# Mixture of experts in an early-fusion kernel: first weights of two experts over all 128 partitions, bias as exact bf16 parts, masked inputs

### What does this kernel compute?

```python
dispatch_w = softmax(logits, axis=-1)            # over the tokens
combine_w = softmax(logits, axis=-2)             # over the experts
y = einsum('btd,bst->bsd', xn, dispatch_w)       # one input of 192 values for each expert and sample
y = einsum('sio,bsi->bso', fc1_weight, y) + fc1_bias      # (64, 192, 768)
y = gelu(y, approximate=False)
y = einsum('sio,bsi->bso', fc2_weight, y) + fc2_bias      # (64, 768, 192)
out = einsum('bsd,bst->btd', y, combine_w)
h = h + out
```

### What was edited?

1. **First weights.** The first 128 of an expert's 192 rows lie on 128 partitions, for both experts of a pair by one DMA of 128 x 2 x 768. The last 64 rows of the even expert lie on partitions 0 to 63 and those of the odd expert on 64 to 127, by two DMAs of 64 x 768. The second weights of a pair come by one DMA in place of two.
2. **Inputs.** `y_all` has 128 partitions. PE makes it by three multiplications 128 wide and six 64 wide; these put the last 64 values of every expert on both halves of the partitions. DVE, and no longer ACT, takes it from PSUM, and multiplies with a mask `kinds` that clears the half that belongs to the other expert of the pair. With zeros there, one multiplication over 128 partitions takes the right expert's rows.
3. **Bias.** The first bias is no longer a row of each weight load. It is loaded once, twice over, split by DVE into three bf16 parts whose sum is exact, and added by eight bf16 multiplications with a picking matrix in each `up`, ahead of the wait for the weights.
4. **Prologue.** DVE scales the first layout. `window_done` is raised after each of the nine steps, and PE's first embedding waits for them one by one.

The core of the diff:

```diff
-                            for c in range(2):
-                                for t, (t0, nt) in enumerate(TTILES):
-                                    mm = pe.matmul(ps[0:HALF, BK5, NS * c:NS * (c + 1)],
-                                                   z[0:nt, t, c:D:2], disp[0:nt, t, :],
-                                                   start=(t == 0), stop=(t == 2))
+                            for t, (t0, nt) in enumerate(TTILES):
+                                pe.matmul(ps[:, BK5, 0:NS], z[0:nt, t, 0:128], disp[0:nt, t, :], start=(t == 0), stop=(t == 2))
+                            for t, (t0, nt) in enumerate(TTILES):
+                                for j in range(2):
+                                    mm = pe.matmul(ps[NS * j:NS * (j + 1), BK5, NS:2 * NS], z[0:nt, t, 128:D], disp[0:nt, t, :],
+                                                   start=(t == 0), stop=(t == 2), skip_group_check=True)
...
-                        act.wait_ge(first_read, 1)
-                        act.wait_ge(gains_in, 16 * TAP_PIECES)
-                        for q in range(WIN2):
-                            last = fn(spread[0][:, q], spread[0][:, q], ACT.Copy, scale=tap(gains, 0, q))
-                        last.then_inc(first_scaled, 1)
...
-                            if moe and h == 11:
-                                ym_mm.wait(act, b - 1)
-                                fn(y_all[0:HALF, :, :, bass.ds(b - 1, 1)],
-                                   ps[0:HALF, BK5, 0:2 * NS].rearrange("p (c s o) -> p c s o", c=2, o=1), ACT.Copy
-                                   ).then_inc(ym_ready.sem, 1)
...
-                        dve.wait_ge(first_scaled, 1)
+                        dve.wait_ge(first_read, 1)
                         dve.wait_ge(gains_in, 16 * TAP_PIECES)
+                        for q in range(WIN2):
+                            dve.tensor_scalar(window_w[:, q, 0:D], window_w[:, q, 0:D], tap(gains, 0, q), None, ALU.mult)
...
+                        if moe:
+
+                            ym_mm.wait(dve, b - 1)
+                            dve.tensor_tensor(y_all[:, :, :, bass.ds(b - 1, 1)],
+                                              ps[:, BK5, 0:2 * NS].rearrange("p (c s o) -> p c s o", c=2, o=1),
+                                              kinds[:].unsqueeze(3), ALU.mult).then_inc(ym_ready.sem, 1)
...
+                    sp.dma_start(w1[p][:, 0:2], fc1[2 * n:2 * n + 2, 0:128].rearrange("j p f -> p j f")).then_inc(w1_in[p], 16)
                     for j in range(2):
-                        s = 2 * n + j
-                        sp.dma_start(w1[2 * p + j][0:HALF], fc1[s].rearrange("(p c) f -> p c f", c=2)).then_inc(w1_in[p], 16)
-                        sp.dma_start(w1[2 * p + j][HALF:HALF + 1, 0, :].rearrange("o (a f) -> o a f", a=16),
-                                     b1[s:s + 1].rearrange("o (a f) -> o a f", a=16)).then_inc(w1_in[p], 16)
+                        sp.dma_start(w1[p][NS * j:NS * (j + 1), 2], fc1[2 * n + j, 128:D]).then_inc(w1_in[p], 16)
...
+                for j in range(2):
+                    sp.dma_start(hidden[0][NS * j:NS * (j + 1)], b1).then_inc(b1_in, 16)
...
+                        for rows, bias_part in ((128, b1_high), (NS, b1_low)):
+                            for j in range(2):
+                                s = 2 * n + j
+                                pe.matmul(ps[B * j:B * (j + 1), bank + h, 0:FH], pick[0:rows, s:s + 1].broadcast_to((rows, B)),
+                                          bias_part[:, cols], start=(rows == 128), stop=False, skip_group_check=True)
+                    pe.wait_ge(w1_in[p], 48 * (n // PAIRS + 1))
...
+                                mm = pe.matmul(ps[B * j:B * (j + 1), bank + h, 0:FH], y_all[:, c, 2 * n + j, :],
+                                               w1[p][:, 2 * c + j * (1 - c), cols], start=False, stop=(c == 1),
```

More of the change, by code:

```diff
@@ L419, in embed @@
                         half, q = divmod(n, WIN2)
+                        if b == 0 and half == 0:
+                            pe.wait_ge(window_done, q + 1)
                         mm = pe.matmul(ps[0:TILE, BK7, half * (D + 1):(half + 1) * (D + 1)],
@@ L899, in prepare @@
                         dve.memset(neg_half[:], -0.5)
+                        dve.memset(kinds[:], 1.0)
                         dve.memset(eps[:], EPS)
@@ L908, in prepare @@
                         dve.memset(kst[0][SINK_ROW:MAX_ROW], 0.0)
+                        for j in range(2):
+                            dve.memset(kinds[NS * j:NS * (j + 1), 1, 1 - j:NS:2], 0.0)
                         dve.memset(xt[HALF:HALF + 1, 0, 1:KEYS], 1.0)
@@ L941, in prepare @@
                                                             in1=window_w[:, q, 0:D], op0=ALU.mult, op1=ALU.add)
-                        last.then_inc(window_done, 1)
+                            last.then_inc(window_done, 1)
                         dve.wait_ge(const_in, 16 * 9)
@@ L1189, in prepare @@
                         pool.memset(yt[HALF:HALF + 1, 0], 1.0)
-                        pool.memset(y_all[HALF:HALF + 1, 0], 1.0)
                         pool.drain().then_inc(pool_prepared, 1)
@@ L1210, in early_fusion_kernel @@
             w1_in, w2_in, o_out = sems("w1_in", PAIRS), sems("w2_in", PAIRS), sems("o_out", PAIRS)
+            b1_in, b1_split = (work.enter_context(nc.semaphore(n)) for n in ("b1_in", "b1_split"))
             b2_in, up_mm, gelu_ready, turn_mm, turned, down_mm, pair_ready = (work.enter_context(nc.semaphore(n)) for n in (
@@ L1278, in up @@
                     p, bank = n % PAIRS, 2 * (n % 2)
-                    pe.wait_ge(w1_in[p], 64 * (n // PAIRS + 1))
+                    if n == 0:
+                        pe.wait_ge(b1_split, 1)
                     if n >= 2:
@@ L1282, in up @@
                     for h in range(2):
+                        cols = slice(FH * h, FH * (h + 1))
+                        for rows, bias_part in ((128, b1_high), (NS, b1_low)):
+                            for j in range(2):
+                                s = 2 * n + j
+                                pe.matmul(ps[B * j:B * (j + 1), bank + h, 0:FH], pick[0:rows, s:s + 1].broadcast_to((rows, B)),
+                                          bias_part[:, cols], start=(rows == 128), stop=False, skip_group_check=True)
+                    pe.wait_ge(w1_in[p], 48 * (n // PAIRS + 1))
+                    for h in range(2):
+                        cols = slice(FH * h, FH * (h + 1))
                         for c in range(2):
-                            kk = HALF + 1 - c
                             for j in range(2):
-                                mm = pe.matmul(ps[B * j:B * (j + 1), bank + h, 0:FH], y_all[0:kk, c, 2 * n + j, :],
-                                               w1[2 * p + j][0:kk, c, FH * h:FH * (h + 1)], start=(c == 0), stop=(c == 1),
+                                mm = pe.matmul(ps[B * j:B * (j + 1), bank + h, 0:FH], y_all[:, c, 2 * n + j, :],
+                                               w1[p][:, 2 * c + j * (1 - c), cols], start=False, stop=(c == 1),
                                                skip_group_check=True)
@@ L1313, in down @@
                             mm = pe.matmul(ps[B * j:B * (j + 1), 6 + n % 2, 0:D], act_t[n % 2][:, c, B * j:B * (j + 1)],
-                                           w2[2 * p + j][:, c, :], start=False, stop=(c == FC - 1), skip_group_check=True)
+                                           w2[p][:, j, D * c:D * (c + 1)], start=False, stop=(c == FC - 1), skip_group_check=True)
                     mm.then_inc(down_mm, 1)
@@ L1340, in load_down @@
                     p = n % PAIRS
-                    for j in range(2):
-                        act.dma_start(w2[2 * p + j][:], fc2[2 * n + j].rearrange("(p c) d -> p c d", c=FC)).then_inc(w2_in[p], 16)
+                    act.dma_start(w2[p][:], fc2[2 * n:2 * n + 2].rearrange("j (p c) d -> p j (c d)", c=FC)).then_inc(w2_in[p], 16)
                 for n in range(PAIRS):
@@ L1387, in take_out @@
                     dve.tensor_copy(pair_out[n % PAIRS][:], ps[:, 6 + n % 2, 0:D]).then_inc(pair_ready, 1)
+                for j in range(2):
+                    dve.tensor_copy(pick[NS * j:NS * (j + 1)], ident[NS * j:NS * (j + 1), NS * j:NS * (j + 1)])
+                dve.wait_ge(b1_in, 32)
+                dve.tensor_copy(b1_high[:], hidden[0][:])
+                dve.drain()
+                dve.tensor_tensor(hidden[1][:], hidden[0][:], b1_high[:], ALU.subtract)
+                dve.drain()
+                dve.tensor_copy(b1_high[NS:128], hidden[1][NS:128])
+                dve.tensor_copy(b1_low[:], hidden[1][0:NS])
+                dve.drain()
+                dve.tensor_tensor(hidden[1][0:NS], hidden[1][0:NS], b1_low[:], ALU.subtract)
+                dve.drain()
+                dve.tensor_copy(b1_low[:], hidden[1][0:NS]).then_inc(b1_split, 1)
                 for n in range(NPAIR + 1):
```

15 lines of the change are left out of this document (9 added, 6 removed).

### Where does the old version spend its time?

One profiled execution on the slowest core, in us unless ns is written; L12 is line 12 of the kernel. 1 busy time (PEld: TensorE's weight loads), 2 busy tenths in 40 slices (PEclk: granted clock), 3 DMA queues, 4 the chain that ended last, 5 costly groups with the idle time before them and its releaser, 6 DMA issues. The chain is left out here.

```text
span 3037.2 us, 71306 instructions
## 1 busy us (share of the span) xinstructions
PE 2758.8 (91%) x24694; PEld 1986.3 (65%) x24694; DVE 1705.4 (56%) x7747; ACT 1606.9 (53%) x3254; POOL 1063.6 (35%) x1879
## 2 busy tenths in 40 slices
PE   5899999999999999999999999999999997688856
PEld 4577777777777777777777777777777765344423
DVE  5366666666666666666666666666666664111133
ACT  1466666666666666666666666666666653100000
POOL 3344444444444444444444444444444441000000
PEclk8899999999999999999999999999999997788877
DMA  3333333333333333333333333333333321899989
GB/s 95 81 95 95 95 95 95 95 95 95 91 96 94 93 95 94 94 93 94 94 92 95 93 93 94 94 94 93 94 91 90 93 76 31 227 274 279 275 218 303
DMA packets 367349, 354.75 MB, mean 117 GB/s; under 512 B 31660, under 2 KB 338541, under 8 KB 366990
## 3 DMA queue, kind: packets, MB, share of 16 engines
q1 hardware_dynamic: 329478, 292.45, 35.6%
q10 hardware_dynamic: 37512, 57.74, 6.3%
HBM read 193.84 MB, written 40.30 MB: 77 GB/s over the span
## 5 line engine op out<-in xcount | busy, mean ns | idle before, releaser
L983 DVE CUSTOM_DVE_ANT_0 ps<-ps,late 128x325 f32<-128x325 f32 (+2 forms) x2304 | 748.4, 395 | 7.6 <-PE ps L463 4.0
L705 ACT ACTIVATE prob<-ps 128x590 f32<-128x590 f32 x768 | 501.6, 661 | 186.1 <-PE ps L486 171.7
L420 PE MATMUL ps<-window_w,xp 108*98 108x193 f32 x2304 | 500.9, 336 | 3.3 <-DVE window_w L940 3.3
L463 PE MATMUL ps<-kst,qst 99*128 99x325 bf16 (+2 forms) x2304 | 330.4, 253 | 38.0 <-DVE negmax L983 31.5
L1167 POOL TENSOR_TENSOR rot<-by 96x324 f32<-96x324 f32 x128 | 111.6, 872 | 686.7 <-DVE by L1078 686.7
L420 PEld LDWEIGHTS ps<-window_w,xp 108*98 108x98 f32 x2304 | 338.2, 166 | 6.8 <-issue 4.2
L661 PE MATMUL ps<-xt,wqk 97*96 97x324 f32 (+1 forms) x1024 | 320.2, 445 | 1.7 <-ACT xt L705 1.7
L463 PEld LDWEIGHTS ps<-kst,qst 99*128 99x128 bf16 (+1 forms) x2304 | 199.4, 106 | 183.4 <-DVE negmax L983 136.5
L983 DVE DVE_READ_ACCUMULATOR2_ANT negmax<- 128x1 f32 (+1 forms) x2304 | 315.9, 137 | 0.0
L502 PE MATMUL ps<-prob,vaug 128*32 128x324 f32 (+2 forms) x4608 | 286.0, 340 | 0.0
L1065 DVE RECIPROCAL rden<-ps 98x12 f32<-98x12 f32 (+1 forms) x192 | 43.3, 226 | 385.7 <-PE ps L680 385.7
(11 more groups left out here) (195 smaller groups left out, 5632.7 us busy)
## 6 DMA issues: line engine op xcount, KB each, us to landing
xw<-in_x_dram SPq DMA_DIRECT2D x384, 189.0 KB
qst<-part SPq DMA_DIRECT2D x768, 60.8 KB
kst<-part SPq DMA_DIRECT2D x768, 60.8 KB
w<-in_L_ffn_fc_weight_dram SPq DMA_DIRECT2D x64, 576.0 KB
w<-in_L_ffn_fc_weight_dram ACTq DMA_DIRECT2D x64, 576.0 KB, 10.9
h_held<-h_new SPq DMA_DIRECT2D x64, 288.0 KB, 3.7
residual_image<-h SPq DMA_DIRECT2D x64, 147.0 KB
h_i<-residual_image SPq DMA_DIRECT2D x16, 588.0 KB
```

The lines of the kernel that those rows point to most:

```text
L420: mm = pe.matmul(ps[0:TILE, BK7, half * (D + 1):(half + 1) * (D + 1)], xp[:, q, TILE * half:TILE * (half + 1)], window_w[:, q, :], start=( ...
L463: mm = pe.matmul(ps[0:nq, bk, col:col + keys], qst[i][0:MAX_ROW, h, q0:q0 + nq], kst[i][0:MAX_ROW, h, 0:keys], start=True, stop=True)
L705: return nc.scalar.activation(out_, in_, f, **kw)
L983: last = dve.tensor_tensor_reduce(out=ps[0:nq, bk, col:col + keys], in0=ps[0:nq, bk, col:col + keys], in1=late[0:nq, gone:gone + keys], sc ...
```

### What were the times without the change?

| | |
|---|---|
| median of 3 runs | 3040.28 us (3039.4 to 3050.72) |
| profiled execution, own time | 3038.94 us |
| its span, first to last instruction | 3037.2 us |
| lies outside the span | 1.7 us |
| mean granted TensorE clock | 0.956 of full |
| PE busy | 2758.8 us (91%) |
| PE weight loads | 1986.3 us (65%) |
| DVE busy | 1705.4 us (56%) |
| ACT busy | 1606.9 us (53%) |
| GpSimd busy | 1063.6 us (35%) |
| DMA, whole span | 354.75 MB, mean 117 GB/s |

### What was expected?

The prediction took DMA engines to bound the experts' stage and PE the batches. Terms -37 (first weights), +1.5 (start), +6 (expert inputs) and -7.6 (prologue) sum to -37.1, giving 3003 us; range 2970 to 3034.

### Did it help?

Run time went down by 1.1%.

| | us | ratio to before, 95% interval |
|---|---|---|
| before | 3039.9 (median, beside the changed kernel) | |
| changed | 3009.3 (3002.3 to 3014.1, four runs) | 0.9889 [0.9859, 0.9919] |
| changed, timed again | 3006.8 (six runs) | 0.9887 [0.9855, 0.9918] |

The change makes the kernel 1.1% faster, by 31 to 34 us; the forecast was 37 (3003). The profiled execution took 3002.3 us, with a span of 3000.5, so it stands at the quick end of its runs. The interval of the ratio, 0.9859 to 0.9919, is a gain of 25 to 43 us; the forecast lies inside it.

The account below looks back on a forecast made before the run.

Parts of the forecast that it names:

- First weights (-37, and +1.5 for the start): Experts' stage: loads over 128 partitions reach 312 GB/s, gaining 37 us; bias loads ahead of them cost 1.5 us.
- 1.0 us per pair, hidden (round 7.2 < 8.2): Each `up`: bias multiplications cost 1.0 us, but PE's 7.2 us round hides within 8.2 us of loads per pair.
- +1.5, first `up` 12 us after the first load: Experts' start: bias loads ahead of first weights cost 1.5 us; first `up` 12 us after SP's first load, DVE's split hidden.
- +6, 0.1 us for the change of width on either side: Expert inputs in 64 batches: pieces cost 1.04 us as before, plus 0.1 us for width changes, +6 us in all.
- the series rival: Expert inputs in batches: narrow 64-wide multiplications run one after another, +34 us in place of +6, 3031 us; chance 0.10.
- Prologue, -7.6: Prologue: DVE's scaling brings additions 4.9 us earlier, and waiting for one correction, not nine, saves 2.7 us; -7.6 us together.
- the bound of -11: Prologue: largest gain considered, 11 us, if DVE's nine scalings need not wait for GpSimd's memset.
- PE is the bound: Experts' stage: loads get so cheap that PE sets the time; stage 248 us, kernel 2989 us; chance 0.25.
- The loads get no cheaper: Experts' first weights: price per byte depends on row length or position, not partitions; kernel 3040 us; chance 0.10.
- Half-width loads are slow: Experts' 64-partition loads, 12.6 MB, run at 113 GB/s, making the kernel slower, +40 us, 3080 us; chance 0.05.
- its estimate of 6.3 us for both kernels: Experts' first weights: 27.2 GB/s per port gives 6.3 us a pair before, and 4.5 plus 1.8 us after.

Follow-up runs that it names:

- stage_only: The kernel before with only the new experts' stage (first weights over 128 partitions, one second-weights load per pair, bf16 bias): 3004.1 us, ratio 0.9881.
- bias_early: The changed kernel with SP issuing the two first-bias loads behind its last batch, into their own tile, not at the experts' start: 3005.7 us, ratio 0.9879.
- pro_only: The kernel before with only the prologue's part of the change (DVE scales the first layout, first embedding waits piece by piece): 3031.3 us, ratio 0.9965.
- full_width: The changed kernel with all first weights of a pair loaded by one transfer over 128 partitions, rows landing at wrong places: 2988.6 us, ratio 0.9823.
- the last version: The changed kernel with last-third weights copied in DRAM for one full-width load, bias loaded behind SP's last batch, low bias part zero-padded to 128 rows: 2975.6 us, 0.9781.

### Why the prediction came out right, and where it was off

**First weights (-37, and +1.5 for the start).** Right in size: `stage_only` gives -36 by its ratio and -37 by the medians, where the two terms make -35.5. The rate came nearly as forecast, 306 GB/s where it said 312. But the place was off. The stage itself gave 25.4 us, it took 271.7 where I said about 260, and I wrote that the mixing isn't touched: a third of the gain (12.2 of 37.6 us) appears there. That the two errors cancel is luck. As I read the traces, PE became the bound in most of the stage, and the transfers ran ahead of it: 81.1 MB had gone by 2860, 7.5 us before the last `down` ended, where 82.1 MB before had gone by 2895, 3 us after it. So the mixing's first loads and the experts' last store stood behind less: in the chain this store takes 8.5 us in place of 14.8. That accounts for most of the 8.0 us that PE waits less; the other 4 us of the mixing I didn't trace. The whole that the transfers set is the experts and the mixing together, 442.3 us before and 404.7 after.

**Bias, "1.0 us per pair, hidden (round 7.2 < 8.2)".** The size is right (1.0 to 1.1), the cover isn't: leaving the bias out gave 8.5 us, far from the 0 that I gave it and from the 32 that it would be without any cover. A mean of 8.2 us of transfers for a pair hid that they come at uneven distances: PE waits 15 us in 7 waits and runs without a wait in between. The measured 306 GB/s and 37 us contain this cost, so the total came right without this term being right.

**Start of the experts, "+1.5, first `up` 12 us after the first load".** Wrong as to when: 16.8 us, since the bias lands only 7.7 us after its issue, with ACT's loads beside it, and both the splitting and the weights come behind. That it costs little is borne out: `bias_early` undid 5.6 us of it and gained 1, within the spread. My sum for it (1.4 us of transfer) isn't the reason.

**Expert inputs, "+6, 0.1 us for the change of width on either side".** This is the term that was mis-sized most. A wide piece costs 0.111 us and a narrow pair 0.058, as forecast, and pairs load together; the series rival is out. But the group costs 0.27 us over before and not 0.1. That would be 17 us in 64 batches; by the mean periods 11 to 15 came through, and 12.3 timed alone. Before there was one change of width, from the 32-wide pieces ahead to L641, which is as wide as L523 behind it; now there are three, and the two new ones cost about 0.15 us each, of which the shorter pieces give 0.02 back. My 0.1 had no row behind it. The copy on DVE cost nothing that can be seen: the period grew by 0.17 to 0.24 us, no more than PE's group did.

**Prologue, -7.6.** Measured alone -10.2 (6 to 15), near the bound of -11; in the changed kernel's trace -10.3, in the trace of `pro_only` -6.2, where the memset of `y_all` is still there. The two steps came as forecast: the additions moved by 5.2 (forecast 4.9), the embedding by 8.7 (7.6). What I left out is the clock. The granted clock of TensorE was 0.50 in the stretch of the first embedding before, and 1.00 after:

```profile
57.90:63.20 5.30, 5.30 (x16) 4.37 (x16) 2.50 (x15) 1.48 (x1) 0.00 (x0) 0.50 0.02 1
```

```profile
49.20:52.00 2.80, 2.79 (x16) 2.43 (x16) 2.80 (x12) 0.30 (x1) 0.00 (x0) 1.00 0.48 136
```

That is 1.2 and 2.4 GHz, with an idle time of 3.31 us and of 0.60 us on PE just ahead, and it gave 2.6 us, and 0.5 in L438 behind it; 1.4 of this PE lost again, waiting for ACT's square: in all -10.3 where the second half of the embedding begins (64.83 before, 54.53 after). And the scalings didn't wait for GpSimd's memset before they started, as I had put it; the first started at 28.16 and was held for its length:

```profile
L925 DVE TENSOR_SCALAR window_w<-window_w,h 108x192 f32<-108x192 f32 x1 | 3.5, 3466 | 0.0
```

```profile
L925 DVE TENSOR_SCALAR window_w<-window_w,h 108x192 f32<-108x192 f32 x8 | 2.1, 328 | 0.0
```

One took 3.47 us, the other eight 0.33 each; the end at 33.65 was forecast as 34.1. This agrees with the rule that the prediction cites from the Trainium skill.

**The rivals.** "PE is the bound" came true for most of the chain through the stage, but not for its time: the stage took 271.7 us where it said 248. It needs full width: there the stage takes 254.4 us and PE waits for first weights only 3.3. That `full_width` is at 2989, the very number of that rival, is chance, since its other terms (+6, -7.6, nothing in the mixing) were off. "The loads get no cheaper" and "in series" are out. "Half-width loads are slow" had the right mechanism at a smaller price: 4.12 us for a MB is 242 GB/s, far from the 145 from which it would have decided. It still takes back 18 us. The port rule of the Trainium skill, which I had set aside because its estimate of 6.3 us for both kernels agreed with no sum, pointed at the thing that was left to gain. The forecast as a whole (3003, measured 3007 to 3009) was also helped by two smaller errors of opposite sign: the expert inputs cost 6 us more than forecast, the prologue gained 3 more.

What stays open: what exactly sets 1.6 in place of 2 for half width, how the 31 us of the last version divide, and where `pro_only` gained the part of its 10 us that its trace doesn't show at the first embedding.

### What carries over to other kernels?

A transfer gets its speed from its own span of partitions: two halves one after the other are not a whole, and a source whose slowest dimension is 2 is worse than either. Where a layout can't be read in one whole transfer, look for a stage with idle DMA engines in which to copy it into one that can.

When you price a bound by a mean (GB/s, us for a pair), ask where it is uneven, and carry the sum on to the next stage that uses the same resource: a gain that one stage can't use may be handed to the next.

On TensorE, order and pad small multiplications so that their height and their layout over the columns change seldom. Zero rows can cost less than the change: here they brought a group from 1.11 to 0.65 us.

### What did the runs show that I had not expected?

- One transfer of 384 KB for each pair, with its source in two stretches, in place of two of 192 KB: 3193 us in place of 3007, at 182 GB/s with DMA engines 57% busy, and at times two of 16.
- Half width costs 1.6 times full width for each byte (4.12 and 2.57 us for a MB), and transfers of the other queue beside it only 9% more (3.00 to 3.27).
- Four changes of height in a group of eight bf16 multiplications cost 0.45 of its 1.11 us; going into or out of pairs of 64-wide pieces in the batches cost about 0.15 us.
- A first start earlier by 5.6 us was worth 1 us, within the spread, where 4 to 6 were expected: PE's waits for first weights grew by 4.5.
